# Feed-forward loop: order of two ACT splits; output matrices added in pairs on DVE

### What does this kernel compute?

```python
# block 0: 8 memory heads, each used by G = 4 output heads (S 1024, HID 512, D 128)
q_sel = sig_q[:, :, ::G, :]
num = jnp.einsum('bshd,hde->bshe', q_sel, M)
retrieved = num / den
out_heads = jnp.repeat(retrieved, G, axis=2)
output = out_heads.reshape(b, s, H * D) @ Wo.T
...
# block 1
g = jnp.einsum('bsh,ih->bsi', nx, gate_w)
u = jnp.einsum('bsh,ih->bsi', nx, up_w)
return jnp.einsum('bsi,hi->bsh', jax.nn.silu(g) * u, down_w)
```

### What does the change do?

In the loop over the 28 chunks, ACT issues `hid_hi` of chunk c ahead of `wf_hi` of chunk c+2 instead of behind it (and ahead of `pre_hi` of block 2 in the four chunks that have one). In block 0, for heads 2 to 7, DVE adds slices 2 and 3 of Wo to slices 0 and 1 in place, one 128 x 1024 operation for each head, and PE then accumulates two products for that head instead of four. Heads 0 and 1 stay as they were.

```diff
--- before.py
+++ after.py
@@ -46,6 +46,7 @@
 WBUFS = 3
 WO_BUFS = 4
 HEADS_AT = (0, 2, 5, 8)
+PAIRED_FROM = 2
 
 H1, D1 = 32, 16
 PAIRS = H1 // 2
@@ -356,7 +357,7 @@
         dve_step, act_step, pool_step = sem("dve_step"), sem("act_step"), sem("pool_step")
         mask_ready = sem("mask_ready")
         wq_hi_ready, wq_ready = map(sem, ("wq_hi_ready", "wq_ready"))
-        mw_done, mw_hi_ready, mw_ready = map(sem, ("mw_done", "mw_hi_ready", "mw_ready"))
+        wo_paired, mw_done, mw_hi_ready, mw_ready = map(sem, ("wo_paired", "mw_done", "mw_hi_ready", "mw_ready"))
         q0_done, q0_ready, q0_exp, q0_relu, sig_ready, prod_ready, den_ready, sig_scaled = map(
             sem, ("q0_done", "q0_ready", "q0_exp", "q0_relu", "sig_ready", "prod_ready", "den_ready", "sig_scaled"))
         sigt_done, sigt_hi_ready, sigt_ready = map(sem, ("sigt_done", "sigt_hi_ready", "sigt_ready"))
@@ -540,6 +541,12 @@
                 dve.tensor_tensor(wq_lo[:, k, :], wq_raw[:, k, :], f32(wq_hi[:, k, :]), ALU.subtract)\
                    .then_inc(wq_ready, 1)
 
+            def pair_wo(h):
+
+                dve.wait_ge(wo0_in[h % WO_BUFS], 16 * (h // WO_BUFS + 1))
+                w = wo0_raw[:, h % WO_BUFS]
+                dve.tensor_tensor(w[:, 0:2], w[:, 0:2], w[:, 2:4], ALU.add).then_inc(wo_paired, 1)
+
             def mw_low(h):
                 dve.wait_ge(mw_hi_ready, h + 1)
                 dve.tensor_tensor(mw_lo[:, h, :], Y0[h % 2], f32(mw_hi[:, h, :]), ALU.subtract).then_inc(mw_ready, 1)
@@ -610,12 +617,22 @@
                     dve.tensor_copy(masks[:], mask_raw[:]).then_inc(mask_ready, 1)
                 if i < NT:
                     q_bias(i)
+                if i == 1:
+                    pair_wo(4)
+                if i == 2:
+                    pair_wo(7)
                 for h in range(first, min(first + 2, last)):
                     mw_low(h)
                 if i + 2 < NT:
                     pre_norm(0, i + 2)
                 if i < NT:
                     sigma(i)
+                if i == 0:
+                    pair_wo(2)
+                    pair_wo(3)
+                if i == 1:
+                    pair_wo(5)
+                    pair_wo(6)
                 for h in range(first + 2, last):
                     mw_low(h)
                 if 2 <= i:
@@ -899,14 +916,14 @@
             for c in range(2 * NJ):
                 if c:
                     gate_silu(c)
+                act.wait_ge(hid_f_ready, c + 1)
+                if c >= 2:
+                    act.wait_ge(down_done, c - 1)
+                split_hi(hid_hi[:, c % 2, :], hid[:, c % 2, :], hid_hi_ready)
                 if c + 2 < 2 * NJ:
                     weight_hi(c + 2)
                 if 0 <= c - NJ - 4 < HALF:
                     pre_hi(2, c - NJ - 4)
-                act.wait_ge(hid_f_ready, c + 1)
-                if c >= 2:
-                    act.wait_ge(down_done, c - 1)
-                split_hi(hid_hi[:, c % 2, :], hid[:, c % 2, :], hid_hi_ready)
                 if c == 3:
                     pre_hi(1, NT - 1)
                 if 8 <= c < 8 + KC:
@@ -1216,12 +1233,17 @@
                     if i == 0:
                         pe.wait_ge(m_in, 16)
                     for h in range(HEADS_AT[i], HEADS_AT[i + 1]):
-                        pe.wait_ge(wo0_in[h % WO_BUFS], 16 * (h // WO_BUFS + 1))
+                        terms = G0
+                        if h >= PAIRED_FROM:
+                            pe.wait_ge(wo_paired, h - PAIRED_FROM + 1)
+                            terms = 2
+                        else:
+                            pe.wait_ge(wo0_in[h % WO_BUFS], 16 * (h // WO_BUFS + 1))
                         if h >= 2:
                             pe.wait_ge(mw_ready, h - 1)
-                        for g in range(G0):
+                        for g in range(terms):
                             ins = pe.matmul(Y0[h % 2], m_raw[:, h], wo0_raw[:, h % WO_BUFS, g],
-                                            start=(g == 0), stop=(g == G0 - 1), skip_group_check=True)
+                                            start=(g == 0), stop=(g == terms - 1), skip_group_check=True)
                         ins.then_inc(mw_done, 1)
                 if 2 <= i:
                     t = i - 2
```

### What did one profiled run look like?

How to read it: one execution, slowest core, us unless ns; L and a number is a source line. 1 busy time by engine, 2 the same in 40 slices (tenths; PEclk the granted TensorE clock), 3 DMA queues, 4 the chain that set the end, 5 groups by cost and what they waited for, 6 DMA issues and landing times.

```text
span 834.9 us, 10347 instructions
## 1 busy us (share of the span) xinstructions
PE 782.8 (94%) x3920; PEld 541.8 (65%) x3920; DVE 491.5 (59%) x913; ACT 371.6 (45%) x647; POOL 247.5 (30%) x216
## 2 busy tenths in 40 slices
PE   5999998899999899999899899999999999999894
PEld 3558887777787678777788555656555454445773
DVE  4455865445412446453466687877877887244654
ACT  3343555332242422322344344655565656885122
POOL 0114555544355565341500020022000103021124
PEclk9999999999999999999999899999999999999998
DMA  9722001422323132210000110000100000000011
GB/s 332 309 71 115 1 1 38 159 85 75 114 76 114 42 110 102 87 38 2 1 1 2 53 40 1 2 2 2 49 3 1 2 1 1 13 1 1 0 39 63
DMA packets 11697, 44.86 MB, mean 54 GB/s; under 512 B 1952, under 2 KB 2848, under 8 KB 10368
## 3 DMA queue, kind: packets, MB, share of 16 engines
q1 hardware_dynamic: 11648, 44.21, 14.9%
HBM read 41.84 MB, written 2.10 MB: 53 GB/s over the span
## 4 chain that ended last, share of the span: by engine, by line
PE 62%; DVE 12%; issue 4%; POOL 4%; ACT 3%; POOLq 0%; ACTq 0%; PEldq 0%; DVEq 0%
PE psum L1403 9%; PE psum L1303 8%; PE psum L1415 8%; PE psum L1163 7%; PE psum L1165 6%; PE psum L1164 6%; DVE hid_lo L585 6%; PE psum L1168 5%; PE psum L1192 3%; PE psum L1194 3%; PE psum L1193 3%; PE psum L1306 2%; PE psum L1406 2%; DVE rowmax L688 2%; ACT hid_hi L809 1%
## 5 line engine op out<-in xcount | busy, mean ns | idle before, releaser
L688 DVE TENSOR_REDUCE rowmax<-psum 128x1 f32<-128x512 f32 (+3 forms) x304 | 185.5, 656 | 47.4 <-PE psum L1306 32.0
L999 ACT ACTIVATE probs<-psum 128x512 f32<-128x512 f32 x288 | 162.1, 602 | 101.6 <-PE psum L1403 61.5
L1018 POOL TENSOR_TENSOR rstd<-ve,mhalf 128x1 f32<-128x1 f32 x64 | 37.2, 582 | 337.4 <-DVE ve L509 329.2
L585 DVE TENSOR_TENSOR hid_lo<-hid,hid_hi 128x512 fp32r<-128x512 f32 x28 | 75.3, 2690 | 92.8 <-ACT hid_hi L809 92.8
L1303 PE MATMUL psum<-kt,qt 128*128 128x512 f32 (+3 forms) x384 | 128.5, 392 | 0.2
L1403 PE MATMUL psum<-qt,kt 128*128 128x512 f32 x288 | 124.7, 455 | 1.1 <-issue 0.6
L1053 POOL TENSOR_TENSOR wf_lo<-wf_raw,wf_hi 128x1536 fp32r<-128x1536 f32 x28 | 98.5, 3517 | 83.7 <-ACT wf_hi L809 83.6
L809 ACT ACTIVATE wf_hi<-wf_raw 128x1536 fp32r<-128x1536 f32 x28 | 41.6, 1486 | 131.2 <-PE psum L1165 125.6
L1403 PEld LDWEIGHTS psum<-qt,kt 128*128 128x128 f32 x288 | 54.1, 192 | 59.8 <-ACT probs L999 48.3
L1192 PE MATMUL psum<-mt_hi,wf_hi 128*128 128x512 f32 x224 | 87.7, 391 | 2.0 <-POOL wf_lo L1053 1.7
L1194 PE MATMUL psum<-mt_hi,wf_lo 128*128 128x512 f32 x224 | 87.2, 389 | 0.0
(11 more groups left out here) (154 smaller groups left out, 1324.7 us busy)
## 6 DMA issues: line engine op xcount, KB each, us to landing
wf_raw<-in_wf SPq DMA_DIRECT2D x28, 768.0 KB, 4.3
wo_raw<-in_wo SPq DMA_DIRECT2D x9, 1024.0 KB, 9.3
x<-in_x SPq DMA_DIRECT2D x8, 256.0 KB, 10.9
wq_raw<-in_wq SPq DMA_DIRECT2D x4, 512.0 KB, 6.5
out<-x SPq DMA_DIRECT2D x8, 256.0 KB, 2.0
we_raw<-in_we SPq DMA_DIRECT2D x4, 382.0 KB, 4.0
wkv_raw<-in_wkv SPq DMA_DIRECT2D x1, 1088.0 KB, 5.1
qbias<-in_c_qbias SPq DMA_DIRECT2D x1, 768.0 KB, 6.6
```

Of the source, the lines that this page charges most:

```text
L585: dve.tensor_tensor(hid_lo[:, c % 2, :], hid[:, c % 2, :], f32(hid_hi[:, c % 2, :]), ALU.subtract)\
L688: dve.tensor_reduce(rowmax[:, b, part, q, j:j + nh], s1_bank(use)[:, 0:nh * kw].rearrange("p (h k) -> p h k", h=nh), X, ALU.max)\
L999: act.activation(probs[:, use % P_BUFS, :], s2_bank(use), ACT.Exp).then_inc(p_ready, 1)
```

### How fast was the old version?

| | before |
|---|---|
| time, median of 3 runs | 839.04 us (838.04 to 840.97) |
| profiled execution, own time / span | 836.72 us / 834.9 us |
| PE busy | 782.8 us (94%) |
| DVE / ACT / POOL busy | 491.5 (59%) / 371.6 (45%) / 247.5 us (30%) |
| mean granted TensorE clock | 0.986 |
| stretch of 150 to 270 us: PE busy | 114.76 of 120 us, clock 1.00 |
| stretch of 270 to 400 us: PE busy | 125.36 of 130 us, clock 1.00 |
| DVE tensor_tensor 128x1024 f32, both operands in SBUF (`wq_lo`) | 1219 ns mean |

### What did the forecast say?

PE was taken to bound both stretches, with other engines mattering where PE waits for them. From 839.0 us, 12 us for the feed-forward and 3.5 us for block 0 were subtracted: 823.5 us, range 818 to 831.

### Faster or slower?

Run time went down by 2.3%.

| | before | after |
|---|---|---|
| time, median | 839.36 us (838.04 to 840.97, 4 runs) | 817.99 us (816.01 to 822.52, 4 runs) |
| ratio after / before | | 0.9766, 95% interval 0.974 to 0.9791 |
| profiled execution, own time / span | 836.72 / 834.9 us | 822.52 / 820.7 us |
| mean granted clock of the profiled execution | 0.986 | 0.980 |

The profiled execution of after is the slowest of its four; the other three took 816.01 to 818.74 us at a mean granted clock of 0.988. First the page of after: span, PE's busy time, and the granted clock in 40 slices.

What follows compares the result with a forecast made beforehand.

Steps and rivals of the forecast that it cites:

- the feed-forward term: Loop over chunks: hid_lo short in 19 chunks at 0.63 us, less about 1.8, plus 2 at first down product: about 12 us.
- the first down product: Start of the feed-forward: it waits 2.7 us, 2 us counted as gained since wf_hi of chunk 2 comes 0.6 us later.
- The four chunks: Feed-forward chunks whose extra transposes fill part of the gap: about 1.8 us taken off the gain.
- Block 0: Folding there: 10.5 us of PE work goes, but DVE's additions delay mw_lo and PE waits before heads 4 and 7: 3.5 us.
- the chain to the last `mw_lo`: Block 0, up to mw_lo of head 7: 3 us earlier if additions and POOL's prod take turns, 6 without.
- The rival of the forecast: Additions idle PE longer than the 10.5 us shed, hid_lo meets POOL elsewhere: some 842 us; chance of slower 0.02.

### Why was the prediction right, and which terms were off?

The forecast was 823.5 us, as 12 us from the feed-forward and 3.5 us from block 0; measured were 817.99 us from 839.36, 21.4 us less, a hundredth of a us below the lower end of the range of 818 to 831. Direction and mechanisms were right, and both terms were too small: with ACT's order changed alone 17.0 us were won, with the additions alone 4.7. Within the feed-forward term two errors cancelled in part, which was luck.

- **The main cause.** In the kernel before, ACT made `wf_hi` ahead of `hid_hi`, so that in 20 of the 28 chunks POOL's `wf_lo` (3.5 us) had just begun when DVE came with `hid_lo`. Both operations read two operands from SBUF, and DVE's took some 3.57 us in 16 chunks and 3.0 in four, where it takes 0.69 us alone. Since the down product waits for `hid_lo` and its end releases the next `wf_hi`, this closed a loop of 8.79 us for a chunk; PE alone needs 8.16 (it is busy all of the time from 205 to 262 us of after, where the chunks stand that far apart). With `hid_hi` first, `hid_lo` is over before POOL starts. With ACT's order changed and nothing else the time went from 839.22 to 822.19 us. That it is in the main the meeting with POOL and not the lateness was shown by a kernel in which ACT's order stayed and POOL was made to wait for `hid_lo`: 824.13 us, with `hid_lo` at 0.69 us. The Trainium skill, in SBUF — State Buffer, section "SBUF: two separate sides", says that a DVE operation with two SBUF inputs and a GpSimd operation that reads SBUF share a pair of ports, which whichever starts first holds as an exclusive lock for its whole instruction. The trace of before agrees: the long `hid_lo` ends at 208.46, 0.55 us behind the end of `wf_lo` at 207.91 (204.41 and 3.50 us), and in after, where it started 1.05 us behind the start of `wf_lo` and not 0.48, it was that much shorter (3.01 us at 308.16) and again ended 0.55 us behind it.
- **Where the feed-forward term was off.** The step was the size: "about 12 us", as 19 long chunks at 0.63 us, less 1.8 for four of them, and 2 at the first down product. The traces give 14.6 us: 11.7 in the loop, where the forecast had 10.2, and 2.9 at the first down product. Of the 11.7, 3.0 come from one place that the forecast did not have: where the first half of the tokens passes to the second, PE waited 1.66 us for `wf_lo` itself, and two down products started 11.13 us apart, which became 8.16. The kernel in which ACT's order stays and POOL waits for `hid_lo` keeps that gap (11.15 us); how the new order closes it was not followed. What is left, `hid_lo` meeting POOL, was worth 8.7 us in the loop, 1.5 less than forecast. The runs give 17.0 us by medians. The other 2.4 us are of the size of the difference in granted clock: a median of 0.989 with ACT's order changed alone against 0.985, at most 3.3 us of 822. At an equal 0.990 the two kernels are 15.1 us apart. That the new order makes the clock hold better is not shown.
- **The four chunks.** The forecast gave back 1.8 us for four chunks, since transposes of the next block fill part of the gap. They do: in the kernel in which POOL waits for `hid_lo`, that operation takes 0.68 us in these chunks and its starts still stand 8.63 to 8.66 us apart, where other chunks have 8.16. The change leaves these four almost as they were. DVE comes to the low part of the transposed tile first, waits for ACT, which makes it behind `wf_hi`, and so meets POOL again. `hid_lo` takes 3.0 us there after the change too, and starts 8.79 us apart:

```profile
307.11 3.51 POOL L1070 TENSOR_TENSOR wf_lo<-wf_raw,wf_hi 128x1536 fp32r<-128x1536 f32 x1 [3.36 <-ACT wf_hi L826]
307.55 0.69 DVE L531 TENSOR_TENSOR mt_lo<-psum,mt_hi 128x512 fp32r<-128x512 f32 x1 [3.21 <-ACT mt_hi L826]
308.16 3.01 DVE L592 TENSOR_TENSOR hid_lo<-hid,hid_hi 128x512 fp32r<-128x512 f32 x1
...
316.96 3.01 DVE L592 TENSOR_TENSOR hid_lo<-hid,hid_hi 128x512 fp32r<-128x512 f32 x1
```

- **Block 0.** The forecast was 3.5 us of 10.5 us of matmuls, since additions in DVE's queue would meet POOL's `prod` and PE would wait for `mw_lo`; it had the chain to the last `mw_lo` 3 us earlier, or 6 without the meeting. With the additions alone the kernel took 834.49 us in place of 839.22, 4.7 us less. The turns are there (two additions in 4.54 us, `prod` in 3.31), and so are the waits (4.3 us at heads 4 and 7, 3.0 the longest). Moved behind the denominators, where POOL is idle, two additions take 2.31 us and the time is 832.31 us, though with an interval that overlaps the other's. The traces bear out the chain. From the folding of head 0 to the first product that needs the last `mw_lo`, before takes 44.16 us, the additions make it 40.04 (4.1 less), the moved additions 38.33 (5.8 less), and half of the folding left out with no additions at all 35.84 (8.3 less). So the additions cost 4.2 of the 10.5 us and their meeting with `prod` up to 1.7 of these; a stretch at half of TensorE's clock (1.2 GHz in place of 2.4), which cost 1.4 us at head 4 in the trace with the additions, is in that difference too.
- **What the forecast had no term for.** With half of the folding left out and no additions the whole kernel won only 5.9 us of those 8.3. In its trace the rest was lost behind that product, where the clock was at half twice more than in before; and the mean granted clock was 0.980 to 0.982 in all four executions against 0.984 to 0.988 in before, worth at most some 3.3 us. With the additions alone the median clock was 0.982 against 0.985 as well, at most 2.5 us. The clock fell at or just behind waits of PE of 2.7 to 3.0 us; that the waits are the cause is likely and not shown.
- **The whole.** 17.0 and 4.7 us make 21.7, and both together measured 21.4. The rival of the forecast, that the additions would cost more than they free (842 us), did not come about.

### What carries over to other kernels?

A DVE operation whose two inputs both lie in SBUF should not be issued while POOL works on SBUF: look for the same operation with two durations in the timeline, and see whether the long one ends just behind POOL's. Reordering the engine that releases both (here ACT), or one wait on POOL, is enough, and here it paid in full because the DVE result closed the loop that PE ran in. Work taken off PE ahead of a dependent chain comes back partly as waits, and here a lower clock came with the waits. Follow a gain stage by stage through the trace, as it can be won in one and lost in the next, and read the mean granted clock of each execution beside its time before giving a difference of some 3 us a cause.

### What did the runs show of the hardware that was not expected?

- A DVE operation with one operand in PSUM was not held up by POOL: the low part of the transposed tile took 0.69 us at 307.55 while `wf_lo` ran from 307.11 to 310.62, and the next operation, with both in SBUF, took 3.01.
- It works both ways: `prod` took 3.31 us in place of 2.39 when DVE's addition had begun 0.16 us ahead of it.
- Waits of PE of 2.75, 2.97 and 2.84 us in block 0 came with a stretch at 1.2 GHz in the traces of the whole change, of the additions alone and of half of the folding left out: it began 0.6 us behind the end of the wait, 0.6 us ahead of it, and 0.5 us behind it. In the first it lasted from 57.1 to 67.4 us, with PE busy for some 8.7 us of it, which costs about 4.4 us as an estimate. This fits with the 822.52 us of that execution at a mean clock of 0.980, beside 816.01 to 818.74 for the others at 0.988.
- The same wait can come with such a stretch and without it. The first down product waits 2.66 us in the kernel before and 2.62 us with the moved additions, and the clock stayed full (1.00 from 165 to 398 us in before). It waits 2.66 us too with the additions alone and with half of the folding left out, and there the clock was at half from 162.1 to 165.5 and from 159.0 to 162.4 us. So in these runs the length of the wait doesn't decide it; what does stays open.

```profile
164.62 0.47 PE L1163 MATMUL psum<-wf_hi,hid_hi 128*128 128x512 f32 x1 [2.66 <-DVE hid_lo L585]
...
162.60 0.76 PE L1180 MATMUL psum<-wf_hi,hid_hi 128*128 128x512 f32 x1 [2.66 <-DVE hid_lo L592]
```

The first row is from before, the second from the additions alone, where the product is stretched by the half clock.
